# Stage C split in two with a PSUM bank of its own, new orders of the stages, and turned probabilities by identity products

## The chip, the cores and the metric

The kernel runs on one core of a Trainium2 chip. The metric is the device time of one execution in microseconds. Every engine of the core has its own queue and works it off in order: TensorE (PE, with its weight loads as PEld), VectorE (DVE), ScalarE (ACT), GpSimd (POOL), and SyncE (SP), which only issues DMAs.

## The reference

The input is 32 batches of 256 rows of 128 numbers (fp32). Four layers follow, each added to its input after a layer norm:

```python
x = x + quantum_attention(layernorm(x))   # stages A and C
x = x + ffn(layernorm(x))                 # stage B: silu(x Wg) * (x Wu), Wd; 384 hidden
x = x + causal_attention(layernorm(x))    # stages E and D: 16 heads of 8
x = x + experts(layernorm(x))             # 8 experts, the 64 best rows of each batch, 512 hidden
```

The quantum attention works within a row: q, k and v (8 heads of 16 complex numbers each) are normed and turned, q and k go through three entangling gates, their 8 x 8 products per row give four circuits of probabilities `softmax(g |q k|^2)`, the square roots of these weight v, and the absolute value of each result is clipped to 1e-6 to 1 before the output product:

```python
amps = sqrt(probs + 1e-12)
weighted = einsum('bsij,bsjd->bsid', amps, v)
co = clip(abs(weighted), 1e-6, 1) * sign(weighted)
y = sum_over_circuits(sup_w * co) @ W_out.T + b_out
```

## The kernel before

A batch is two tiles (T = 2) of 128 rows. Every stage is a Python generator for each engine (`vector_a`, `tensor_e` and so on), and each `yield` in it ends a piece. `together` takes the generators of the stages of one pass and steps them in the order of a string: in `PE_ORDER = "E4A1E1..."` four pieces of E are issued, then one of A, and so on. There is one string for each engine. The main loop (`sequences`) is a software pipeline: a pass holds stage A of batch b, C of b-1, B of b-2, and E and D of b-3. As there are 32 batches, 28 passes lie in the loop, some fill it before and three drain it; in the last, part of the expert layer's start is mixed in. The experts follow.

What the stages do, with the lines that matter:

- A: norm, transposes of the normed rows (L740), qkv product (L745) into both banks of `pa`, its square and copy by ScalarE (L702, L703), norm powers by GpSimd (L663), the gates by VectorE, ScalarE and GpSimd (L542 to L566, L671, L676), v (L577).
- C: signs of v (L588 to L590), products of q and k (L597 to L608, with L683 on GpSimd), softmax over 8 (L613 to L622, exponents L720), square root (L727, which loads another table of ScalarE than the exponents). v and the square roots go out to DRAM and come back spread (`send_values` to `spread_amps`). The weighted sum (`wsum`, L762) is 64 small products, half into each bank of `pa`; then the absolute value (L732), the clip (L650, L652), the output product (L769, eight fp32 products) and the addition of x0 to x1 (L634).
- B: norm, transposes (L984, L985), gate and up products of three chunks (L992, L993) into `pa`, tanh (L898), two operations of VectorE (L801, L802), the down products (L1001), x2 (L808). Chunks 0 and 1 are handled together, each in a bank, chunk 2 alone.
- E: transposes of the normed x2 (L1011), qkv (L1016, L1018), then for each pair of the 16 heads the scores (L1033, L1036, L1039, into `pd`), their max by VectorE (L822, L823), and for each head the exponents (L935, L936), the turn of the 128 x 384 probabilities by three transposes into the bank `pb` (L1048), its copy (L943), and for every four heads the values (L1058, L1060) into `pc`. At the end ScalarE copies `pc` to `o_raw` (L958).
- D: transposes of `o_raw` (L1084), division by the sums (L832, L833), transposes, output product (L1093), x3 (L842), norm, transposes (L1098), the router's logits (L1103) and their softmax.

The bank `pa` (two of the eight) serves A, B and C in turn: C's `wsum` waits for B's x2 of the batch before and for A's qkv copies, A waits for x1, B for A's copies. `pd` is used by scores and by D: the second scores of a batch wait for the logits of the batch before to be read. The turns share `pb`: turn s waits for the copy of turn s-1 and for the exponents of s.

## Time and profile before

| | us |
|---|---|
| median of 3 runs | 2394.31 |
| lowest, highest | 2393.43, 2396.03 |
| profiled execution | 2397.09 |
| its span | 2395.3 |
| TensorE, VectorE busy | 1690.9, 1663.7 |
| ScalarE, GpSimd busy | 1288.6, 1224.9 |
| mean granted clock of TensorE | 0.775 |

The span is the time from the first to the last instruction of the profiled execution. The granted clock is a share of 2.4 GHz; at any moment it is 0.5 (1.2 GHz) or 1.0, so 0.775 means 45% of the time at the lower level. A row of a group gives line, engine, operation, what it writes and reads, shapes, count, then the busy time, the mean length of one in ns, and the idle time of the engine before it with what ended it. A timeline row gives start and length in us, and in brackets the idle time before it.

### The profile page before, as it was taken

What the parts mean: (1) busy time and instruction counts of PE and PEld (TensorE: products, weight loads), DVE (VectorE), ACT (ScalarE), POOL (GpSimd) and SP (SyncE); (2) the same over time, 40 slices, a digit from 0 to 9 for tenths busy, and PEclk for the clock granted to TensorE, in tenths of its full rate; (3) what the DMA queues carried; (4) which work ended last, traced back from release to release, by engine and by line L of the source; (5) the groups of instructions that cost most, each with busy time, mean ns of one, the idle gap of its engine ahead of it and who ended that gap; (6) DMA issues with size and microseconds to landing.
All of it is one profiled execution on the core that took longest, in us unless ns stands there. A gap on an engine that the chain in (4) does not pass through costs nothing.

```text
span 2395.3 us, 42691 instructions
## 1 busy us (share of the span) xinstructions
PE 1690.9 (71%) x14047; PEld 1180.4 (49%) x14047; DVE 1663.7 (69%) x3113; ACT 1288.6 (54%) x2982; POOL 1224.9 (51%) x1169
## 2 busy tenths in 40 slices
PE   1267777777777777777777777786777777967590
PEld 0145545545555555555555554554555544745470
DVE  8788787888788878888888888878887641301020
ACT  2256566666566666665666666666666545423230
POOL 4544444454454444444444444444444115888787
PEclk6668787778777777877887787778777767989795
DMA  3001100001011001000000010001000001233233
GB/s 101 20 19 23 23 22 22 22 22 26 18 26 25 22 20 25 22 22 22 22 22 22 22 24 22 22 22 23 23 22 20 21 9 43 44 43 40 46 36 33
DMA packets 211006, 64.69 MB, mean 27 GB/s; under 512 B 147591, under 2 KB 202768, under 8 KB 210961
## 3 DMA queue, kind: packets, MB, share of 16 engines
q1 hardware_dynamic: 188386, 47.31, 8.6%
q0 software_dynamic: 22528, 16.79, 5.1%
q8 instruction: 27, 0.44, 0.1%
q14 instruction: 19, 0.15, 0.0%
q10 hardware_dynamic: 46, 0.00, 0.0%
HBM read 34.70 MB, written 29.36 MB: 27 GB/s over the span
## 4 chain that ended last, share of the span: by engine, by line
PE 39%; DVE 23%; issue 13%; POOL 13%; ACT 9%; DVEq 1%; DMA 0%; POOLq 0%; ACTq 0%
POOL out_x L1260 7%; PE pb L1048 6%; PE pa L769 5%; DVE arena L823 4%; DVE arena L603 3%; PE pd L1039 3%; PE pa L992 3%; PE pd L1036 3%; POOL arena L1250 2%; PE pa L993 2%; PE pc L1058 2%; ACT arena L943 2%; POOL arena L498 2%; PE pa L1001 2%; DVE arena L601 2%
## 5 line engine op out<-in xcount | busy, mean ns | idle before, releaser
L1048 PE MATMUL pb<-ident,arena 128*128 128x128 f32 x1536 | 328.9, 333 | 209.5 <-ACT arena L943 197.3
L663 POOL TENSOR_TENSOR arena<-arena,neg_half 128x32 f32<-128x32 f32 x64 | 265.0, 4159 | 272.4 <-DVE arena L532 272.4
L1048 PEld LDWEIGHTS pb<-ident,arena 128*128 128x128 f32 x1536 | 202.0, 166 | 368.6 <-ACT arena L936 217.1
L943 ACT ACTIVATE arena<-pb 128x384 f32<-128x384 f32 x512 | 252.3, 493 | 160.5 <-PE pb L1048 157.8
L671 POOL TENSOR_TENSOR arena<-state,c_cross 128x448 f32<-128x448 f32 x128 | 146.7, 1167 | 345.7 <-DVE state L555 218.4
L936 ACT ACTIVATE arena<-pd,arena 128x256 f32<-128x256 f32 x512 | 246.4, 481 | 0.0
L935 ACT ACTIVATE arena<-pd,arena 128x128 f32<-128x128 f32 x512 | 190.1, 371 | 98.5 <-DVE arena L823 96.0
L1260 POOL DMA_INDIRECT out_x<-arena x128 | 202.4, 1581 | 39.0 <-issue 38.1
L495 POOL TENSOR_TENSOR arena<-arena,eps_t 128x2 f32<-128x2 f32 x128 | 47.7, 373 | 307.9 <-DVE arena L856 178.9
L1308 DVE TENSOR_TENSOR arena<-pa,arena 128x512 f32<-128x512 f32 x32 | 22.1, 692 | 251.6 <-PE pa L1349 231.4
L822 DVE TENSOR_REDUCE arena<-pd 128x2 f32<-128x256 f32 x256 | 107.4, 420 | 109.1 <-PE pd L1039 107.2
L1039 PE MATMUL pd<-arena 32*128 32x256 f32 x1024 | 175.2, 422 | 0.0
L823 DVE TENSOR_REDUCE arena<-pd 128x2 f32<-128x512 f32 x256 | 174.0, 680 | 0.0
L1322 ACT ACTIVATE arena<-pd,b 128x512 f32<-128x512 f32 x128 | 87.9, 687 | 132.3 <-PE pd L1338 132.3
L603 DVE TENSOR_REDUCE arena<-arena 128x128 f32<-128x2048 f32 x64 | 145.8, 2279 | 0.1
L1250 POOL DMA_INDIRECT arena<-xn_scratch,arena x128 | 123.2, 963 | 41.0 <-issue 38.6
L1036 PE MATMUL pd<-arena 32*128 32x128 f32 x1024 | 139.4, 352 | 0.0
L683 POOL TENSOR_TENSOR arena<-arena,state 128x1024 f32<-128x1024 f32 x64 | 132.8, 2076 | 3.5 <-DVE arena L597 3.5
L1033 PE MATMUL pd<-mask_qk,ident_b 128*128 128x256 bf16 x512 | 110.5, 302 | 26.9 <-ACT arena L920 26.9
L602 DVE TENSOR_TENSOR arena<-arena,state 128x1024 f32<-128x1024 f32 x64 | 126.9, 1983 | 1.2
L992 PE MATMUL pa<-arena,w_gate_t 128*128 128x256 f32 x192 | 87.2, 549 | 56.3 <-DVE arena L802 55.8
L769 PE MATMUL pa<-w_out_t,arena 128*128 128x128 f32 x512 | 116.3, 420 | 12.3 <-DVE arena L652 11.7
(244 smaller groups left out, 4243.0 us busy)
## 6 DMA issues: line engine op xcount, KB each, us to landing
arena<-v_rows_scratch SPq DMA_DIRECT2D x512, 8.0 KB
amps_scratch<-arena SPq DMA_DIRECT2D x32, 256.0 KB, 2.0
arena<-amps_scratch SPq DMA_DIRECT2D x32, 256.0 KB, 3.3
x_land<-in_L_attn_query SPq DMA_DIRECT2D x32, 128.0 KB, 2.1
arena<-in_L_attn_query SPq DMA_DIRECT2D x32, 128.0 KB, 2.1
v_rows_scratch<-arena SPq DMA_DIRECT2D x32, 128.0 KB, 1.9
out_x<-x SPq DMA_DIRECT2D x32, 128.0 KB, 1.8
xn_scratch<-xn_d SPq DMA_DIRECT2D x32, 128.0 KB, 1.8
```

What stands on the lines that cost most here:

```text
L603: yield from L(v.tensor_reduce(gram[:, t, 0:2, :].rearrange("p k n -> p (k n)"), prod[:, :, :].rearrange("p k (n d) -> p (k n) d", d=HD), ...
L663: g.tensor_tensor(of_tile(rnorm)[:, :, c], of_tile(ssq)[:, :, c], of_tile(neg_half)[:, :, c], ALU.pow).then_inc(S("a_rnorm"), 1)
L769: mm = pe.matmul(pa[:, t, 0:128], clipped[:, t * DQ + d, :], w_out_t[:, d, :], start=(d == 0), stop=(d == DQ - 1))
L823: v.tensor_reduce(n_max[:, 1, 2 * n:2 * n + 2], pd[:, s, 128:384], AX, ALU.min).then_inc(S("b_m"), 1)
L935: act.activation(p[:, 0:128], bank[:, 0:128], ACT.Exp, bias=n_max[:, 0, s:s + 1], scale=-1.0)
L936: act.activation(p[:, 128:384], bank[:, 128:384], ACT.Exp, bias=n_max[:, 1, s:s + 1], scale=-1.0)\
L943: act.activation(p_t[:, s % 8, :], pb[:, 0:384], ACT.Copy).then_inc(S("b_pt"), 1)
L1036: pe.matmul(o[:, 0:128], q_m[rows_of, r, 0:P], k_t[rows_of, 0:P], start=False, stop=True, skip_group_check=True)
L1039: mm = pe.matmul(o[:, 128:384], q_m[rows_of, r, P:2 * P], k_t[rows_of, :], start=False, stop=True, skip_group_check=True)
L1048: mm = pe.transpose(pb[:, j * P:j * P + P], p_raw[:, s % 3, j * P:j * P + P], ident[:, :])
L1250: gp.indirect_dma_start(x_rows[m][:, e, :], None, written.rearrange("b n e -> (b n) e"), bass.IndirectOffsetOnAxis(ap=chosen_row[:, c:c + ...
L1260: gp.indirect_dma_start(out.rearrange("b n e -> (b n) e"), bass.IndirectOffsetOnAxis(ap=chosen_row[:, c:c + 1], axis=0), y_exp[:, (NX * g ...
```

## The change

Stage C ends behind the square root. The rest of it (`wsum`, absolute value, clip, output product, x1) becomes stage F, which runs one pass later, in the same pass as B of the same batch. `pa` is divided: its second bank (`c_bank`) belongs to F alone, its first (`ab_bank`) to A and B. With one bank each, some things go one after the other: the qkv products and their copies tile by tile, the halves of `wsum` (the second waits for the clip of the first), the three chunks of gate and up, and all down products stand behind the third chunk. All order strings are new; in TensorE's the first half of `wsum` opens a pass, the output product stands among the first turns, and D ends the pass. On SyncE the load of x0 waits for the x1 of the batch before, now a pass later. The tiles `mag` and `clipped` move within the arena, so the expert layer's first copy waits for the last `amps_out`. In stage E the three transposes of a turn become three fp32 products with the identity matrix. The diff, cut to its core (the same substitution of banks and of the counts of semaphores recurs in the parts left out; SyncE's sequence is otherwise only regrouped):

```diff
--- before.py
+++ after.py
@@ -43,21 +43,22 @@
...
-DVE_C_STEPS = 18
-DVE_B_STEPS = 12
+DVE_C_STEPS = 16
+DVE_F_STEPS = 2
+DVE_B_STEPS = 13
...
-POOL_ORDER = "A1C1B1C1A2C1A4D1B1D1"
-ACT_ORDER = "E7A1E1A1E3A1B1E6B1E6B1E5A1C1E2C1E4C1A1E3B1E3A1D1C1D1C1D1B1D1"
-PE_ORDER = "E4A1E1A1E3B1E7B1E12B1E3B1D3C2D2C1"
-DVE_ORDER = "C1A1C1A1C2B1C1B1E2C2A1C1E1C1E1C1A1C1E1C2E1C1A1C3E1A1C3A2B1E1B1A3B2A1D2B1A1D3A1B1A1B1C4D2A1D2A1C1"
+POOL_ORDER = "A1C1F1B1C1A5D1A1B1D1"
+ACT_ORDER = "E2F1E5A1E2F1A1E1A1E5A1E3B1E2B1E2B1E4C1E4A1E2B1E1C1E5A1E1C1E1B1D1A1D2B1D1"
+PE_ORDER = "F1E3F1E1A1E1A1E2F1E1A1E6B1E1B1E7B1E8B1D3B1D2"
+DVE_ORDER = "C2A1F2A1C5E1C1F2E1C1E1C1F1B2A2E1C1E1C3E1C2B1C1E1B1A4B1E1A1C3A1B1A2D2A1B2D3B3A1D2A2D1A1D1"
...
+        mag = first("mag", [P, 2, 512])
+        clipped = first("clipped", [P, T * DQ, P])
...
+        ab_bank, c_bank = pa[:, 0, :], pa[:, 1, :]
...
+        def vector_f(v, b):
+            count_f[0] = 0
             for h in range(2):
                 yield from vector_clip(v, b, h)
                 yield
...
-            v.tensor_tensor(x1[:, :, :], x0[:, :, :], pa[:, :, 0:128], ALU.add).then_inc(S("x1_ready"), 1)
-            assert count_c[0] == DVE_C_STEPS, count_c[0]
+            v.tensor_tensor(x1[:, :, :], x0[:, :, :], c_bank[:, 0:256].rearrange("p (t n) -> p t n", t=T), ALU.add)\
+                .then_inc(S("x1_ready"), 1)
...
+        def gpsimd_f(g, b):
             g.wait_ge(S("x0_in"), 16 * b + 16)
...
+            for t in range(T):
+                if t == 0 and not (isinstance(b, int) and b == 0):
+                    act.wait_ge(S("a_venc"), b)
+                act.wait_ge(S("a_qkv"), 2 * b + t + 1)
+                act.activation(qkv_sq[:, t * 384:t * 384 + 384], ab_bank[:, 0:384], ACT.Square).then_inc(S("a_sq"), 1)
+                act.activation(qkv[:, t, :], ab_bank[:, 0:384], ACT.Copy).then_inc(S("a_qkvb"), 1)
+                yield
...
+        def scalar_f(act, b):
             for h in range(2):
                 act.wait_ge(S("a_wsum"), 2 * b + h + 1)
-                act.activation(mag[:, h, :], pa[:, h, :], ACT.Abs).then_inc(S("a_mag"), 1)
+                act.activation(mag[:, h, :], c_bank, ACT.Abs).then_inc(S("a_mag"), 1)
...
-            if not (isinstance(b, int) and b < 2):
-                pe.wait_ge(S("x1_ready"), b - 1)
+            if not (isinstance(b, int) and b < 3):
...
-                pe.wait_ge(S("a_qkvb"), b + 2)
+                if t:
+                    pe.wait_ge(S("a_qkvb"), 2 * b + t)
+                pe.matmul(ab_bank[:, 0:384], xnt_a[:, t * P:t * P + P], w_qkv_t[:, :], start=True, stop=True).then_inc(S("a_qkv"), 1)
+                yield
...
+        def tensor_f(pe, b):
             if not (isinstance(b, int) and b == 0):
-                pe.wait_ge(S("x2_ready"), b)
+                pe.wait_ge(S("x1_ready"), b)
             pe.wait_ge(S("v_spread"), 16 * XG * b + 16 * XG)
...
+                if h:
+                    pe.wait_ge(S("a_clip"), 2 * b + 1)
...
-                    mm = pe.matmul(pa[:, t, 0:128], clipped[:, t * DQ + d, :], w_out_t[:, d, :], start=(d == 0), stop=(d == DQ - 1))
+                    mm = pe.matmul(c_bank[:, t * P:t * P + P], clipped[:, t * DQ + d, :], w_out_t[:, d, :], start=(d == 0), stop=(d == DQ - 1))
...
-            for h, (cs, banks_of) in enumerate(FFN_PARTS):
-                v.wait_ge(S("b_tanh"), 2 * b + h + 1)
-                yield from L(v.scalar_tensor_tensor(tanh_g[:, cs, :], tanh_g[:, cs, :], 1.0, pa[:, banks_of, 0:256], ALU.add, ALU.mult))
-                v.tensor_tensor(hid_t[:, cs, :], tanh_g[:, cs, :], pa[:, banks_of, 256:512], ALU.mult).then_inc(S("b_hid"), 1)
+            for c in range(NCH):
+                v.wait_ge(S("b_tanh"), NCH * b + c + 1)
+                yield from L(v.scalar_tensor_tensor(tanh_g[:, c, :], tanh_g[:, c, :], 1.0, ab_bank[:, 0:256], ALU.add, ALU.mult))
+                v.tensor_tensor(hid_t[:, c, :], tanh_g[:, c, :], ab_bank[:, 256:512], ALU.mult).then_inc(S("b_hid"), 1)
                 yield
...
-                pe.wait_ge(S("a_qkvb"), b + 3)
+                pe.wait_ge(S("a_qkvb"), 2 * b + 6)
...
-                if c == 2:
-                    yield
-                    pe.wait_ge(S("b_hid"), 2 * b + 1)
-                pe.matmul(pa[:, c % 2, 0:256], w_gate_t[:, c * P:c * P + P], xnt_b[:, :], start=True, stop=True)
-                mm = pe.matmul(pa[:, c % 2, 256:512], w_up_t[:, c * P:c * P + P], xnt_b[:, :], start=True, stop=True)
                 if c:
-                    mm.then_inc(S("b_gu"), 1)
+                    pe.wait_ge(S("b_hid"), NCH * b + c)
+                pe.matmul(ab_bank[:, 0:256], w_gate_t[:, c * P:c * P + P], xnt_b[:, :], start=True, stop=True)
+                pe.matmul(ab_bank[:, 256:512], w_up_t[:, c * P:c * P + P], xnt_b[:, :], start=True, stop=True).then_inc(S("b_gu"), 1)
+                yield
+            pe.wait_ge(S("b_hid"), NCH * b + NCH)
             for c in range(NCH):
-                if c == 2:
-                    yield
-                    pe.wait_ge(S("b_hid"), 2 * b + 2)
                 for t in range(T):
-                    mm = pe.matmul(pa[:, 1, t * P:t * P + P], hid_t[:, c, t * P:t * P + P], w_down_t[:, c, :],
+                    mm = pe.matmul(ab_bank[:, t * P:t * P + P], hid_t[:, c, t * P:t * P + P], w_down_t[:, c, :],
                                    start=(c == 0 and t == 0), stop=(c == NCH - 1), skip_group_check=True)
             mm.then_inc(S("b_ffn"), 1)
             yield
...
-                for j in range(3):
-                    mm = pe.transpose(pb[:, j * P:j * P + P], p_raw[:, s % 3, j * P:j * P + P], ident[:, :])
+                for j in range(0, 3):
+                    mm = pe.matmul(pb[:, j * P:j * P + P], p_raw[:, s % 3, j * P:j * P + P], ident[:, :], start=True, stop=True)
                 mm.then_inc(S("b_p_read"), 1)
...
+            if h == 0:
+                v.wait_ge(S("amps_out"), 16 * B)
...
-            pe.wait_ge(S("x1_ready"), B)
+            pe.wait_ge(S("x1_ready"), B - 1)
...
-                together(eng, stages, {"A": b, "C": b - 1, "B": b - 2, "E": b - 3, "D": b - 3}, order)
...
+                together(eng, stages, {"A": b, "C": b - 1, "F": b - 2, "B": b - 2, "E": b - 3, "D": b - 3}, order)
...
+        LAST_BUT_ONE = {"F": B - 1, "B": B - 1, "E": B - 2, "D": B - 2}
...
+                send(sp, b - 1)
                 sync_d(sp, b - 3)
-                load_x0(sp, b)
-            send_values(sp, B - 2)
...
+            together(g, stages, LAST_BUT_ONE, POOL_ORDER)
             gpsimd_numbers(g)
-            together(g, stages, LAST_BUT_ONE, POOL_ORDER)
```

## Rows read from the trace of the kernel before

**Rows 1.** The page, part 1: busy time, share of the span, instructions.

```profile
PE 1690.9 (71%) x14047; PEld 1180.4 (49%) x14047; DVE 1663.7 (69%) x3113; ACT 1288.6 (54%) x2982; POOL 1224.9 (51%) x1169
```

**Rows 2.** Windows: passes; us, busy by engine (instructions), granted clock, DMA share, GB/s.

```profile
192.30:1844.00 1651.70, 1236.34 (x11033) 860.02 (x11034) 1362.84 (x2520) 1028.50 (x2464) 781.89 (x785) 0.78 0.10 22
...
1076.00:1137.40 61.40, 46.69 (x395) 32.93 (x396) 48.68 (x90) 36.80 (x89) 27.22 (x29) 0.75 0.09 21
...
1900.30:1956.80 56.50, 45.21 (x391) 31.64 (x392) 28.12 (x89) 27.15 (x72) 6.24 (x17) 0.74 0.02 6
```

**Rows 3.** Chain of waits in two passes: start us, us, what.

```profile
1028.97 3.50 PE pa L769 x16
...
1067.89 1.22 PE pa L992 x2
1069.11 0.85 PE pa L993 x2
1069.96 1.71 PE pa L1001 x8
```

**Rows 4.** Windows: head and body of one pass, then shorter stretches; columns as before.

```profile
1017.30:1036.87 19.57, 12.69 (x185) 10.26 (x186) 13.60 (x44) 8.01 (x21) 8.83 (x16) 0.83 0.07 20
1036.87:1076.00 39.13, 30.01 (x211) 19.25 (x209) 35.08 (x46) 28.64 (x69) 20.10 (x14) 0.79 0.11 23
1028.80:1032.40 3.60, 3.60 (x18) 3.60 (x19) 1.95 (x6) 0.63 (x2) 0.24 (x1) 0.53 0.00 0
1032.50:1036.90 4.40, 3.08 (x22) 2.03 (x20) 3.58 (x18) 2.51 (x9) 2.23 (x5) 1.00 0.10 30
...
1923.80:1936.90 13.10, 12.14 (x64) 7.50 (x66) 7.60 (x24) 8.29 (x23) 0.00 (x0) 0.51 0.01 2
```

**Rows 5.** Timeline of TensorE; the last two at the lower clock, as the first.

```profile
1006.64 1.08 PE L1058 MATMUL pc<-arena,v_one 128*32 128x256 f32 x8
...
1020.39 0.71 PE L1093 MATMUL pd<-w_o,arena 128*128 128x128 f32 x4 [0.47 <-ACT arena L963]
...
1021.03 2.13 PE L762 MATMUL pa<-arena 128*32 128x64 f32 x128
...
1056.58 0.55 PE L1048 MATMUL pb<-ident,arena 128*128 128x128 f32 x3
...
1059.40 0.55 PE L1048 MATMUL pb<-ident,arena 128*128 128x128 f32 x3
...
1923.84 0.90 PE L1048 MATMUL pb<-ident,arena 128*128 128x128 f32 x3 [0.71 <-ACT arena L936]
...
1928.23 0.90 PE L1048 MATMUL pb<-ident,arena 128*128 128x128 f32 x3
```

**Rows 6.** Groups by form, whole span, TensorE: count, busy us, mean ns, idle before.

```profile
L1048 PE MATMUL pb<-ident,arena 128*128 128x128 f32 x1536 | 328.9, 333 | 209.5 <-ACT arena L943 197.3 <-ACT arena L936 12.2
...
L1349 PE MATMUL pa<-w,arena 128*128 128x128 f32 x1024 | 121.9, 279 | 0.0
...
L769 PE MATMUL pa<-w_out_t,arena 128*128 128x128 f32 x512 | 116.3, 420 | 12.3 <-DVE arena L652 11.7
```

**Rows 7.** Timeline of ScalarE and VectorE in one pass.

```profile
1008.63 1.18 ACT L727 ACTIVATE arena<-arena,tiny 128x512 f32<-128x512 f32 x1
...
1032.60 0.42 DVE L634 TENSOR_TENSOR arena<-arena,pa 128x256 f32<-128x256 f32 x1 [1.57 <-PE pa L769]
...
1036.87 0.42 DVE L822 TENSOR_REDUCE arena<-pd 128x2 f32<-128x256 f32 x1 [0.66 <-PE pd L1039]
```

**Rows 8.** Groups by form, whole span, ScalarE and VectorE.

```profile
L602 DVE TENSOR_TENSOR arena<-arena,state 128x1024 f32<-128x1024 f32 x64 | 126.9, 1983 | 1.2
...
L601 DVE TENSOR_TENSOR arena<-state,arena 128x1024 f32<-128x1024 f32 x64 | 87.8, 1371 | 0.1
...
L727 ACT ACT_TABLE_LOAD x32 | 41.1, 1283 | 0.6
...
L802 DVE TENSOR_TENSOR arena<-arena,pa 128x256 f32<-128x256 f32 x32 | 13.5, 422 | 1.1
```

More of the change, by code:

```diff
@@ L508, in build @@
         link_c, count_c = chain("dve_c", DVE_C_STEPS)
+        link_f, count_f = chain("dve_f", DVE_F_STEPS)
         link_b, count_b = chain("dve_b", DVE_B_STEPS)
@@ L744, in tensor_a @@
             for t in range(T):
-                mm = pe.matmul(pa[:, t, 0:384], xnt_a[:, t * P:t * P + P], w_qkv_t[:, :], start=True, stop=True)
-            mm.then_inc(S("a_qkv"), 1)
-            yield
-        def tensor_c(pe, b):
-            if not (isinstance(b, int) and b == B - 1):
-                pe.wait_ge(S("a_qkvb"), b + 2)
+                if t:
[3 more added lines that the diff above has]
+        def tensor_f(pe, b):
             if not (isinstance(b, int) and b == 0):
-                pe.wait_ge(S("x2_ready"), b)
+                pe.wait_ge(S("x1_ready"), b)
             pe.wait_ge(S("v_spread"), 16 * XG * b + 16 * XG)
@@ L761, in tensor_c @@
                     for q in range(NQ):
-                        mm = pe.matmul(columns(pa[32 * q:32 * q + 32, h, :])[:, g, :, :, :],
+                        mm = pe.matmul(columns(c_bank[32 * q:32 * q + 32, :])[:, g, :, :, :],
                                        amps_t[:, n, :], of_row[:, :, :, DQ * q:DQ * q + DQ], start=True, stop=True)
@@ L979, in tensor_b @@
             if not isinstance(b, int):
-                pe.wait_ge(S("a_qkvb"), b + 3)
+                pe.wait_ge(S("a_qkvb"), 2 * b + 6)
             elif b + 3 <= B:
-                pe.wait_ge(S("a_qkvb"), b + 3)
+                pe.wait_ge(S("a_qkvb"), 2 * b + 6)
             pe.wait_ge(S("b_xn"), 4 * b + 2)
-            pe.transpose(pa[:, 0, 0:128], xn_b[:, 0, :], ident[:, :])
-            pe.transpose(pa[:, 0, 128:256], xn_b[:, 1, :], ident[:, :]).then_inc(S("b_xnt"), 1)
+            for t in range(T):
+                mm = pe.transpose(ab_bank[:, t * P:t * P + P], xn_b[:, t, :], ident[:, :])
+            mm.then_inc(S("b_xnt"), 1)
             yield
@@ L1391, in pieces_of @@
         def pieces_of(order):
-            runs = order.replace("A", " A").replace("B", " B").replace("C", " C").replace("D", " D").replace("E", " E").replace("S", " S").split()
+            runs = order.replace("A", " A").replace("B", " B").replace("C", " C").replace("D", " D").replace("E", " E").replace("F", " F").replace("S", " S").split()
             return "".join(r[0] * int(r[1:]) for r in runs)
```

92 lines of the change are left out of this document (39 added, 53 removed).

## Prediction

> **What bounds the kernel now.** I read the page first [rows 1]: no engine is full; VectorE is busy 69% of the span, TensorE 71%. The windows from one copy of `o_raw` (L958, once a batch) to the next come second [rows 2]. The 28 full passes take 1651.7 us, 58.99 each, at a mean granted clock of 0.78. The pass of 61.4 us holds 48.68 of VectorE's work and has the clock at 0.75; a draining pass in which VectorE has only 28.12 to do still lasts 56.5. So VectorE's sum is not the bound. The chain of waits shows what is [rows 3]: a ring through stages E and D of one batch. It runs from the `o_raw` copy through D's products and norm to the logits (L1103), then through 3.50 us of stage C's output product (L769), which only stands in TensorE's queue ahead of the next batch's first transpose (L1011), then through scores, max, exponents, sixteen turns and values to the next copy.
>
> I cut a pass in two [rows 4]. The head, from the copy to the next batch's first max (L822), is 19.57 us, the body from there to the next copy 39.13; VectorE works 13.60 and 35.08 in them.
>
> **The clock.** From 1923.8 to 1936.9 TensorE works 12.14 of 13.10 us and is granted 0.51, the lower level (1.2 GHz) [rows 4]. That stretch holds turns, scores and values: transposes, and products on 32 rows or into 32 columns. Stage C's output products, on the full array, stand at 0.53, and right behind them the grant is 1.00 (2.4 GHz). I read from this that work of the second kind is followed by a rise and turns as they are now are not. A body at 0.79 has (1 - 0.79)/0.5 = 42% of its time at the lower level.
>
> The Trainium skill, page "TensorE: Matmul & The Clock Gate", section "Part 4: PE-mode transpose", says that a transpose doesn't count as busy for this clock. By that rule the stretch at 0.51 had to stay low, and the trace agrees.
>
> **The turn (L1048).** Three transposes take 0.55 us at 2.4 GHz (fast, below) and 0.90 at 1.2 GHz (slow) [rows 5]. From turn to turn over a pair with its scores it is 1059.40 - 1056.58 = 2.82 fast and 1928.23 - 1923.84 = 4.39 slow; at 42% slow the mean is 3.48. An fp32 product is two instructions where a transpose is one: 512 for 32 x 8 products at L769, 1536 for 32 x 48 transposes at L1048 [rows 6]. So a turn becomes six instructions. Four at 2.4 GHz take 0.71 [rows 5]; with 0.28 for the first (the mean length in the expert stream at that clock, L1349) each further one adds 0.14, and six take 1.00. That stream as a whole runs at 121.9/1024 = 0.12 each, which gives 0.87 [rows 6]. Sixteen at 1.2 GHz take 3.50 on the chain, 0.22 each [rows 3]; six with the first's length of 0.42 make 1.5. The extra is 0.32 to 0.45 fast, and I take 0.38, between rows equally near; slow it is 0.6. All sixteen turns lie on the ring, since one bank (`pb`) makes turn, copy and turn follow one another. A fast pair becomes 2.82 + 0.76 = 3.58 against 3.48 now: eight pairs, +0.8 us, if the clock stays high.
>
> The Trainium skill, page "Perfetto Trace Analysis", section "Transposes", speaks against this edit: a logical transpose should be a transpose, not a matmul. By that rule there is only a loss, 16 x 0.38 to 16 x 0.6, 6 to 10 us a pass. The rows allow that if the clock stays where it is; that is rival (1).
>
> **Other terms of the body.** A time at 1.2 GHz becomes one at 2.4 GHz as 0.90 becomes 0.55 in a turn, a factor of 0.6. Values: L1058's eight instructions take 1.08 slow [rows 5], L1060's half of the columns about 0.6; four such groups, 42% of the time, save 4 x 0.42 x 0.67 = 1.1. Gate and up of one chunk are 1.22 + 0.85 = 2.07 slow [rows 3], 1.25 fast. Two chunks stay in the body, -0.7; the third goes behind the last values, where TensorE waits for the `o_raw` copy anyway, -1.6. The first down products (1.71 [rows 3]) go into D, where `wsum` (2.13 [rows 5]) stood beside D's norm: -1.7, and back on the path if that cover fails. The output product comes in: +2.2 (16 x 0.12 to 16 x 0.14 and the first's length; 3.5 if slow). ScalarE's square root takes 1.18 [rows 7] with a table load of 1.28 before it [rows 8] and another for the next exponent, 3.74 in mid-body. Now it follows the last turn's copy, beside the values, and the reload falls into D: worth 0 to 2.1. The chain names neither, as TensorE has gate, up and down to do in that stall, so I take -1.0. Sum: 0.8 - 1.1 - 0.7 - 1.6 - 1.7 + 2.2 - 1.0 = -3.1, a body of 36.0.
>
> VectorE's part is the other limit. The new order puts two more of stage C's long pieces into the head (L601 and L602, 1.37 and 1.98 on the mean; L602 could be as short as L601) and both operations of the third chunk (0.42 each) [rows 8], and takes out a norm, one clip and the x1 addition, five short operations that I put at 0.42 each as well: +1.5 to +2.1. With 1.5, 35.08 - 1.5 = 33.6 stay in the body, and the smaller FFN chunks add a few tenths. That fits under 36.0.
>
> **The head.** The wait for L769 (1.57) and 0.66 before the first max go [rows 7]; 1.5 of VectorE's work comes. Two waits are added: x2 stands behind all of the down products instead of a third, and half of `wsum` (1.1) stands before L1011. I take 0.8 for both, as L1011 also waits for E's norm. 19.57 - 2.23 + 1.5 + 0.8 = 19.6, and 0.4 more because VectorE's order leaves hardly a gap there: 20.0. The other moves I cost at nothing. `wsum` now waits at the start of a pass for data whose square root ends near the end of the pass before; all of D (TensorE's way to the logits, 11.7 us by [rows 3, 4]) covers the two DMAs. If that fails, E stands behind it in TensorE's queue. The second half of `wsum` gets a new wait, for VectorE's first clip; the second scores and stage A stand behind it in TensorE's queue. That clip has five pieces of stage C between itself and the first max, so the scores are there in time. On SyncE the x0 load moves behind the same sends and waits for an x1 that is made early in a pass; x0 is next wanted a pass later. On GpSimd the bias addition moves ahead of the norm, before its long powers. VectorE gets one new wait, for the last `amps_out` ahead of the rows' copy in a draining pass, behind which its max of E is queued; that DMA was sent a pass before. ScalarE's smaller copies cost it a few tenths of a us, on an engine with 36.80 of 61.40 [rows 2].
>
> **Sum.** 20.0 + 36.0 = 56.0, and 0.5 for the beat of pass and clock: 56.5 against 58.99, -2.5 x 28 = -70. In the draining passes (0.74) slow pairs of 4.39 become 3.58; two of the three have most of their body slow, and I take -10 in all. The start and the expert part stay. The profiled execution took 2397.09 (span 2395.3); 2397.1 - 80 = 2317, and it was 2.8 above the median: 2315.
>
> **Rivals.** (1) The clock doesn't stay high. At 0.79 a pair costs 3.48 + 2 x (0.58 x 0.38 + 0.42 x 0.6) = 4.42, the body 39.1 + 7.5 + 2.9 - 1.6 - 1.7 - 1.0 = 45.2, and a pass 65.2, in all about 2565. Between it goes by the line: at 0.90 the body is 40.4, and the time 2445. It decides at 0.94; above, the change wins. For it: VectorE's long pieces leave TensorE waiting in mid-body, and what it does then is mostly scores and values. Against it: six full-array instructions in every turn. (2) The single bank. FFN chunks now hand over three times a pass instead of twice, qkv twice instead of once, each through ScalarE or VectorE. If these two hand-overs come late by as much as the wait for L769 did (1.57 each), 3.1 eats the 2.5: about 2395. (3) VectorE becomes the only bound, with half of its 10 idle us a pass gone: 54.0, 2255. (4) The products come out as the same single instructions and the clock stays: only the moves are left, about 1 us a pass, 2365.
>
> **Chances.** Forecast 0.50; (1) near 0.90, 0.20, and with an unchanged clock 0.06; (2) 0.13; (3) 0.08; (4) 0.03. The range 2260 to 2465 leaves out the unchanged clock, a part of (1) and half of (3). Faster by over 0.2% (what a measurement of this kernel can tell): the forecast, (3), (4) and a little of (2), 0.63; within 0.2% 0.07; slower 0.30.
>
> **What would show it.** L1048's successor x3072; a granted clock above 0.94 in the bodies and TensorE no busier than now; L769's successor gone from behind the logits; `o_raw` copies 56 to 57 us apart; the first max 20 us behind the copy. Wrong it would be if the clock in the bodies stays under 0.94, if the sum of VectorE's waits for `x1` and the first max grows, or if TensorE waits for `amps_t`.

## The result and the profile after

The changed kernel takes 2458.45 us (median of 8 runs, 2455.26 to 2463.32), the kernel before beside it 2392.46 us (8 runs). The ratio is 1.0278, 95% interval 1.0265 to 1.0292: slower by 2.8%, where 2315 us and a faster kernel were forecast. The time lies inside the range of 2260 to 2465 only because a part of rival (1) was in it.

The page of the changed kernel, part 1, answers to [rows 1]:

```profile
PE 1879.0 (76%) x15583; PEld 1390.7 (56%) x15583; DVE 1725.6 (70%) x3177; ACT 1292.2 (52%) x3078; POOL 1250.4 (51%) x1169
```

TensorE has 188 us more of work, VectorE 62 more. Of VectorE's increase 50 us lie in one small operation, L535, which took 0.18 us on the mean before (L532) and takes 1.74 now; it is back at 0.25 in the run with the early max below. The trace shows why it is long: it runs beside GpSimd's product L691 of the second tile and ends with it:

```profile
1138.26 2.05 POOL L691 TENSOR_TENSOR arena<-arena,state 128x1024 f32<-128x1024 f32 x1
1138.51 1.84 DVE L535 TENSOR_SCALAR arena<-arena 128x48 f32<-128x48 f32 x1
```

In this run it starts beside L691 in 30 of 32 batches and takes 1.67 to 1.95 us; in the other two it takes 0.19. It lies in the part of the pass behind turn 2, whose length is the same with and without it (below), so it isn't what made the kernel slower.

Windows of the changed kernel (us, busy time by engine, granted clock), answering to [rows 2, 4]: the 28 full passes, one pass, its head up to the first max, its body, and three stretches of the pass.

```profile
186.40:1900.30 1713.90, 1410.95 (x12376) 1051.28 (x12376) 1421.30 (x2577) 1031.69 (x2550) 806.08 (x784) 0.81 0.10 21
...
1101.50:1162.90 61.40, 50.61 (x442) 37.73 (x442) 50.72 (x93) 36.81 (x92) 28.76 (x28) 0.81 0.10 21
1101.50:1123.50 22.00, 16.25 (x188) 12.12 (x188) 18.10 (x41) 10.06 (x24) 12.16 (x18) 0.69 0.20 52
1123.50:1162.90 39.40, 34.36 (x254) 25.61 (x254) 32.62 (x53) 26.75 (x68) 16.60 (x11) 0.87 0.04 4
1118.10:1124.80 6.70, 3.88 (x86) 2.46 (x86) 6.60 (x8) 3.21 (x10) 5.92 (x6) 1.00 0.12 39
1124.90:1135.00 10.10, 9.64 (x40) 7.84 (x41) 7.07 (x9) 4.78 (x14) 0.00 (x0) 0.50 0.13 13
1135.10:1162.90 27.80, 24.62 (x216) 17.67 (x214) 24.15 (x41) 21.64 (x54) 15.92 (x10) 1.00 0.00 0
```

A pass is 1713.9 / 28 = 61.21 us against 58.99. That is 62 us of the 66 by which the spans differ; the three draining passes take 11 more, and the first copy of `o_raw` comes 6 earlier. From the third on, 26 passes are alike to 0.1 us, and the clock has the same pattern in each, where before the passes varied from 56.8 to 61.5. So one pass tells for all 26. The head is 22.0 where I had 20.0, the body 39.4 where I had 36.0. And the body has one stretch of 10.1 us in which TensorE works 9.64 us, at the lower level throughout; behind it the clock stays high.

The timeline of VectorE at the end of this head, with start and length:

```profile
1119.21 1.23 DVE L604 TENSOR_TENSOR arena<-state,arena 128x1024 f32<-128x1024 f32 x1
1120.47 3.13 DVE L605 TENSOR_TENSOR arena<-arena,state 128x1024 f32<-128x1024 f32 x1
1123.52 0.41 DVE L833 TENSOR_REDUCE arena<-pd 128x2 f32<-128x256 f32 x1
...
1132.67 1.22 DVE L605 TENSOR_TENSOR arena<-arena,state 128x1024 f32<-128x1024 f32 x1
```

GpSimd in the same time:

```profile
1120.45 2.06 POOL L691 TENSOR_TENSOR arena<-arena,state 128x1024 f32<-128x1024 f32 x1
```

And TensorE, with the idle time before an instruction in brackets:

```profile
1119.47 0.60 PE L1047 MATMUL pd<-arena 32*128 32x256 f32 x4
...
1122.26 0.44 PE L752 MATMUL pa<-ident,arena 128*128 128x128 f32 x2
1125.36 1.65 PE L1056 MATMUL pb<-ident,arena 128*128 128x128 f32 x6 [2.65 <-ACT arena L947]
...
1128.18 1.49 PE L1056 MATMUL pb<-ident,arena 128*128 128x128 f32 x6
...
1131.61 3.67 PE L782 MATMUL pa<-w_out_t,arena 128*128 128x128 f32 x16
1135.12 0.83 PE L1056 MATMUL pb<-ident,arena 128*128 128x128 f32 x6
```

Read together: the scores for the first max (L833) end at 1120.1, but two amplitude products stand ahead of the max in VectorE's queue. The second (L605) takes 3.13 us beside GpSimd's product of the same size (L691), and 1.22 a few us later, when GpSimd has nothing to do. So the max starts at 1123.52, and TensorE idles 2.65 us, from 1122.70, before the first turn (L1056). The grant falls within that gap, at 1124.8, and turns 0 and 1 (1.65, 1.49), the qkv product of the first tile, the third scores and the output product (3.67) all run at the lower level. ScalarE waits 5.06 us there for turn 2. The change itself put the max there. In the kernel before, it stood ahead of both amplitude products and started 19.57 us behind the copy, at 1036.87 [rows 4, 7]; the same two products followed it (its timeline):

```profile
1038.99 1.22 DVE L601 TENSOR_TENSOR arena<-state,arena 128x1024 f32<-128x1024 f32 x1
1040.24 3.10 DVE L602 TENSOR_TENSOR arena<-arena,state 128x1024 f32<-128x1024 f32 x1
...
1049.31 1.21 DVE L602 TENSOR_TENSOR arena<-arena,state 128x1024 f32<-128x1024 f32 x1
```

So the collision was there before, behind the max, and the second tile's L602 was free of it then too.

The first two passes of the changed kernel have the late max too. TensorE idles 1.88 and 2.69 us ahead of turn 0 in them and the grant falls, but it is back after some 3 us instead of 10; they take 58.2 and 58.3 us. The low stretch of the second of them:

```profile
268.20:271.40 3.20, 2.88 (x9) 2.19 (x10) 3.17 (x5) 2.15 (x6) 0.00 (x0) 0.50 0.20 21
```

So whatever a gap does to the clock, it doesn't by itself make the 10 us.

Two of the waits, one of VectorE and one of ScalarE (total us, times, longest); before:

```profile
ACT arena L943 <- PE pb L1048: 157.8, 216, 3.4
...
DVE arena L822 <- PE pd L1039: 107.2, 114, 5.4
```

and after:

```profile
ACT arena L954 <- PE pb L1056: 267.7, 238, 5.5
...
DVE arena L833 <- PE pd L1047: 107.1, 75, 5.9
```

The max's own wait didn't grow, as it is VectorE's queue that makes it late; ScalarE's wait for the turns grew by 110 us.

### The profile page after: what moved, and what is told of

It is laid out like the page before. It is cut to its first block and busy times, and to the rows that moved or that the text cites. A ratio compares the mean times of both kernels' runs of the same rounds, so it can differ in the third digit from the quotient of the medians.

```text
span 2461.7 us, 46118 instructions
## 1 busy us (share of the span) xinstructions
PE 1879.0 (76%) x15583; PEld 1390.7 (56%) x15583; DVE 1725.6 (70%) x3177; ACT 1292.2 (52%) x3078; POOL 1250.4 (51%) x1169
## 5 line engine op out<-in xcount | busy, mean ns | idle before, releaser
L1056 PE MATMUL pb<-ident,arena 128*128 128x128 f32 x3072 | 506.1, 306 | 139.9 <-ACT arena L947 78.6
L1056 PEld LDWEIGHTS pb<-ident,arena 128*128 128x128 f32 x3072 | 428.3, 208 | 272.4 <-issue 156.4
L679 POOL TENSOR_TENSOR arena<-state,c_cross 128x448 f32<-128x448 f32 x128 | 174.5, 1383 | 275.7 <-DVE state L558 193.0
L833 DVE TENSOR_REDUCE arena<-pd 128x2 f32<-128x256 f32 x256 | 106.7, 417 | 107.2 <-PE pd L1047 107.1
L1047 PE MATMUL pd<-arena 32*128 32x256 f32 x1024 | 166.8, 404 | 0.0
L606 DVE TENSOR_REDUCE arena<-arena 128x128 f32<-128x2048 f32 x64 | 145.3, 2271 | 0.1
L605 DVE TENSOR_TENSOR arena<-arena,state 128x1024 f32<-128x1024 f32 x64 | 137.0, 2141 | 1.2
L1044 PE MATMUL pd<-arena 32*128 32x128 f32 x1024 | 134.4, 341 | 0.0
L691 POOL TENSOR_TENSOR arena<-arena,state 128x1024 f32<-128x1024 f32 x64 | 132.6, 2072 | 2.2 <-DVE arena L600 2.2
L1365 PEld LDWEIGHTS pa<-w,arena 128*128 128x128 f32 x1024 | 122.0, 198 | 7.2 <-issue 7.2
L775 PE MATMUL pa<-arena 128*32 128x64 f32 x4096 | 99.5, 267 | 30.8 <-DMA arena<-amps_scratch 23.5
```

The costliest lines, as they stand in the source:

```text
L606: yield from L(v.tensor_reduce(gram[:, t, 0:2, :].rearrange("p k n -> p (k n)"), prod[:, :, :].rearrange("p k (n d) -> p (k n) d", d=HD), ...
L679: ins = g.tensor_tensor(gate_r[:, c, :, :], st[:, 1 - c, :, HD:E], c_cross[:, l, 0:GW].unsqueeze(1).broadcast_to([P, 4, GW]), ALU.mult)
L1047: mm = pe.matmul(o[:, 128:384], q_m[rows_of, r, P:2 * P], k_t[rows_of, :], start=False, stop=True, skip_group_check=True)
L1056: mm = pe.matmul(pb[:, j * P:j * P + P], p_raw[:, s % 3, j * P:j * P + P], ident[:, :], start=True, stop=True)
L1365: mm = pe.matmul(o, h_act[:, e % 2, f, m * P:m * P + P], w2[:, e, f, :], start=(f == 0), stop=(f == NF - 1))
```

## The experiments

All times are medians of four runs beside the kernel before on the same chip (2392.99 to 2394.95 us); "a pass" is the mean of the 28. In these kernels the passes differ from each other by 1 to 6 us, so a timeline shows one pass; where the means over the 28 say something else, they stand beside it.

**The two halves of the change, each alone.** First the changed kernel with the transposes back:

```diff
-mm = pe.matmul(pb[:, j * P:j * P + P], p_raw[:, s % 3, j * P:j * P + P], ident[:, :], start=True, stop=True)
+mm = pe.transpose(pb[:, j * P:j * P + P], p_raw[:, s % 3, j * P:j * P + P], ident[:, :])
```

> The changed kernel with the turns put back to transposes; split stages, single bank and orders stay. Theory P (the products' own length is what was lost): a turn costs 0.55 / 0.90 us again where the products took 0.83 to 0.94 at the higher clock and 1.49 to 1.65 at the lower; 16 turns give back 16 x 0.3 = 5 us of TensorE a pass, of which the chain through the turn and ScalarE's copy feels most: the pass falls from 61.44 to about 57, the time to 2458 - 28 x 4 = about 2345 us. Theory S (the single bank and the orders lost it): the pass stays within 1 us of 61.44, time 2430 to 2470 us. Theory C (only the products hold the clock up, and without them it falls): the granted clock of a pass falls from 0.81 to under 0.78 and the time stays above 2458 us.

Measured: 2324.76 us, ratio 0.9711 (0.9691 to 0.9730), a pass 56.30 (one of the four runs took 2361.33, the others 2321.48 to 2326.25). Theory P's number, nearly (2345). Stage F, the single banks and the orders are together worth -69 us without the products; theory S, my rival (2), is out as an explanation of the slowdown. Theory C had the clock right (0.77 in the passes) and the time wrong.

Then the reverse, the kernel before with the same line turned the other way:

> The kernel before with one edit, products in place of the transposes of the turn. Theory P: a turn costs 0.3 us more at the higher clock, 0.6 more at the lower; 5 to 7 us of TensorE a pass, of which 2 to 5 reach the end: 2392 + 28 x 3.5 = about 2490 us, TensorE busy some 170 us more. Theory S: the products are nearly free in the old order, 2380 to 2410 us. Theory C: the granted clock rises by 0.04 or more over the run and the time falls below 2392, to 2340 us or so.

Measured: 2421.68 us, ratio 1.0106 (1.0082 to 1.0130), a pass 59.58 against 58.99. All its passes in one window:

```profile
191.90:1860.00 1668.10, 1266.69 (x12377) 958.43 (x12378) 1360.33 (x2520) 1034.34 (x2465) 783.06 (x785) 0.90 0.10 22
```

The clock goes from 0.78 [rows 2] to 0.90, and the time goes up. None of the three theories had this time: P said 2490, S 2410 at the most, C less than before. The products do raise the clock's share, and the time is longer all the same. They cost 28 us in the old order and 134 in the new one, so something in the new order multiplies their price.

The run with transposes points at what. With the max as late there, turn 0 comes as late (23.9 us behind the copy on the mean, 23.8 with products), but the clock ahead of it is lower (0.52 on the mean from 10 to 20 us behind the copy, 0.68 with products), and TensorE idles 0.5 us at the most ahead of turn 0 where it idles 2.65 with products. I read it so: with products TensorE is done sooner with what stands ahead of turn 0, and the late max makes an idle gap of that. The price has two parts: from turn 0 to turn 2 a pass takes 9.5 us with products and 7.0 with transposes, and from there to the next copy 27.9 and 25.4.

**The first max.** One piece of VectorE's order moved in the changed kernel: the max goes between L604 and L605.

```diff
-DVE_ORDER = "C2A1F2A1C5E1C1F2E1..."
+DVE_ORDER = "C2A1F2A1C4E1C2F2E1..."
```

> The changed kernel with one move on VectorE: the first maximum of a pass goes ahead of the amplitude product that took 3.13 us just before it. If the head of a pass (22.0 us from one copy of the output to the first maximum's successor) carries through to the pass, the pass falls by 2 us and the time by 28 x 2 = 56, to about 2402 us. If the pass is held by its clock pattern (26 passes alike to 0.1 us at 61.44), the 2 us turn up as a longer wait or a lower clock later in the pass and the time stays at 2450 to 2460 us.

Measured: 2305.41 us, ratio 0.9629 (0.9612 to 0.9646), a pass 55.70. I expected 56 us at the most and got 153. VectorE's timeline in this run (the copy before it is at 962.15):

```profile
979.82 1.23 DVE L604 TENSOR_TENSOR arena<-state,arena 128x1024 f32<-128x1024 f32 x1
980.97 0.42 DVE L833 TENSOR_REDUCE arena<-pd 128x2 f32<-128x256 f32 x1
...
981.90 2.30 DVE L605 TENSOR_TENSOR arena<-arena,state 128x1024 f32<-128x1024 f32 x1
```

TensorE's:

```profile
983.09 0.83 PE L1056 MATMUL pb<-ident,arena 128*128 128x128 f32 x6
...
987.63 2.05 PE L782 MATMUL pa<-w_out_t,arena 128*128 128x128 f32 x16 [0.80 <-DVE arena L660]
989.80 0.68 PE L1056 MATMUL pb<-ident,arena 128*128 128x128 f32 x4
```

And the stretch from 978.6 to the next copy:

```profile
978.60:1017.70 39.10, 33.92 (x340) 24.59 (x340) 35.44 (x58) 29.71 (x77) 21.90 (x16) 1.00 0.05 10
```

The gain of 5.9 us in this pass has two parts. From the copy to turn 0: 20.94 against 1125.36 - 1101.50 = 23.86, so 2.9. From turn 0 to turn 2: 6.71 against 9.76, so 3.0; the same instructions, with the clock at 1.00 instead of 0.50. From turn 2 to the next copy it is 27.9 against 27.8: nothing else changed. Over the 28 passes the same three parts are 21.8, 6.0 and 27.9 us on the mean against 23.8, 9.5 and 27.9, so 2.0 of the gain lie ahead of turn 0 and 3.5 between turns 0 and 2.

**Is it the idle TensorE that costs the clock?** In the two runs above the idle time and the late max go together. Here the max stays late and only TensorE's idle time is filled: products of the identity with itself, overwritten at once, ahead of the second scores, which had time to spare.

```diff
+if n == 1:
+    for _ in range(5):                     # 2 in the second run
+        for _, o in heads_of:
+            pe.matmul(o[:, 0:128], ident[:, :], ident[:, :], start=True, stop=True, skip_group_check=True)
```

> The changed kernel with ten more fp32 products of 128 columns (identity by identity, overwritten at once) on TensorE ahead of the second pair of scores, where it stood idle for 2.65 us before the first turn; nothing waits for them but scores that had 3 us to spare. If it is the idle TensorE ahead of the first turn that drops the clock to its lower level for the 10.2 us around the first turns and the output product, the filler holds the clock, turn 0 to turn 2 falls from 9.8 us towards the 6.8 of the run with the early maximum, the pass from 61.4 to 58.5 and the time to about 2375 us although TensorE does more work. If the low stretch has another cause, the time stays at 2458 us or rises by up to 28 x 1.

Measured: 2375.67 us, ratio 0.9916 (0.9900 to 0.9933), a pass 58.17. TensorE's timeline, where the copy is at 1000.13 and the turn has line 1060:

```profile
1019.70 2.50 PE L1043 MATMUL pd<-ident 128*128 128x128 f32 x20
...
1023.96 0.94 PE L1060 MATMUL pb<-ident,arena 128*128 128x128 f32 x6 [0.32 <-ACT arena L947]
...
1027.92 2.05 PE L782 MATMUL pa<-w_out_t,arena 128*128 128x128 f32 x16
1029.81 0.83 PE L1060 MATMUL pb<-ident,arena 128*128 128x128 f32 x6
```

Two windows of the same pass:

```profile
1003.40:1016.90 13.50, 11.18 (x96) 8.94 (x96) 10.53 (x34) 4.40 (x11) 4.89 (x12) 0.50 0.23 49
1017.30:1057.60 40.30, 36.21 (x360) 26.87 (x360) 35.80 (x56) 29.03 (x76) 21.36 (x14) 1.00 0.05 10
```

In this pass turn 0 starts where it did, 23.83 us behind the copy; turn 2 now comes 5.85 us later instead of 9.76. The forecast of 2375 for this run was made from the clock alone, and its number came out in part by luck: on the mean of the 28 passes turn 0 to turn 2 fell further than forecast, from 9.5 to 5.6 us, and turn 0 came 0.9 later, as in 9 passes the low stretch of the head lasts longer. In none of the 28 do the first turns have a low stretch of their own. So it is shown that the fall in front of the first turns comes from TensorE standing idle there, and that filling the gap is worth 83 us. 640 more instructions on TensorE make the kernel faster, and its busy time falls, from 1879.0 to 1834.8.

> The changed kernel with four identity products ahead of the second pair of scores, where the run with the filler had ten. If what matters is how long TensorE stands idle ahead of the first turn (2.65 us without, none with ten), four leave 1.5 us of it: the low stretch at the first turns stays in some passes and goes in others, and the time lies between the two, 2390 to 2450 us. If the gain came from something else in that run, such as the later second scores, it scales or vanishes: 2376 or 2458.

Measured: 2368.70 us, ratio 0.9895 (0.9878 to 0.9911), a pass 58.02. Four products are as good as ten, and my "between the two" was wrong: they leave 1.0 us of idle time in half of the passes and none in the others, and in none of the 28 do the first turns have a low stretch of their own (turn 0 to turn 2 takes 5.6 us on the mean, and turn 0 comes 0.8 later than without filler). There are stages in between all the same, in other runs: the next two below have the fall in some passes, and for some 3 us.

**Why is the max late?** GpSimd's product L691 cut in the loop to one head of eight (the result then isn't the reference's):

```diff
-g.tensor_tensor(by_pair(prod_third[:, t, :]), over_j(q_both[:, t, :]), ...
+i = slice(0, 1) if t == 0 and not isinstance(b, int) else slice(0, NH)
+g.tensor_tensor(by_pair(prod_third[:, t, :])[:, i], over_j(q_both[:, t, :])[:, i], ...
```

> The changed kernel, where GpSimd's amplitude product of the first tile multiplies one head of eight in the loop, so that its output isn't the reference's; it takes about a fifth of a us instead of 2.06. If VectorE's 3.13 us are due to the collision with it, that product takes 1.2 to 1.6 us, the first maximum comes at 20.3 to 20.8 us instead of 22.3, the first turn at 22 instead of 23.8, and the low stretch at the first turns goes: 1.9 + 3.0 us a pass, about 2320 us. If the collision is only with the output's clip or another engine's work, it stays 3.1 us and the time 2450 us or more.

Measured: 2324.83 us, ratio 0.9721 (0.9705 to 0.9737). The group of L605 (count, busy us, mean ns), first in the changed kernel:

```profile
L605 DVE TENSOR_TENSOR arena<-arena,state 128x1024 f32<-128x1024 f32 x64 | 137.0, 2141 | 1.2
```

and with GpSimd's product cut:

```profile
L605 DVE TENSOR_TENSOR arena<-arena,state 128x1024 f32<-128x1024 f32 x64 | 90.9, 1421 | 1.2
```

VectorE's own work didn't change, and it is 46 us shorter: the collision is shown. In 7 of the 28 passes the clock still falls ahead of turn 0, for some 3 us, where TensorE idles 1.0 to 1.2 us. The Trainium skill, page "GPSIMD Engine Reference", section "1. Specifications", says that GpSimd shares VectorE's way to SBUF and contends with it when VectorE reads two inputs from there; L605 does, and the runs agree.

The traces say more than that the two collide. Wherever L605 (L602 before) starts while L691 (L683) runs, in all of the runs here, it ends 1.08 to 1.09 us after that product, however much of it was left; where GpSimd does nothing beside it, it takes 1.21 to 1.23. L535, which reads a single tensor, ends 0.04 to 0.05 us after L691 when it starts beside it. The reduction L606, of 128 x 2048 numbers, takes 2.25 to 2.29 us beside L691 or not. So the first two wait out GpSimd's product, and the reduction doesn't. It goes the other way too: the bias sum (L697), which starts beside L605 in the changed kernel, takes 1.70 us there, and 0.73 in the next run below, where it goes ahead of L691. In the pass of that run looked at, L691 starts beside L605 instead, and takes 3.02 us where it took 2.06.

The same collision avoided with all work kept: GpSimd's sum of x0 and the bias goes ahead of L691.

```diff
-POOL_ORDER = "A1C1F1B1C1A5D1A1B1D1"
+POOL_ORDER = "A1F1C1B1C1A5D1A1B1D1"
```

> The changed kernel with one move on GpSimd: the bias sum of the residual goes ahead of its first amplitude product, which starts 18.9 us after the copy and ran beside VectorE's amplitude product (3.13 us there, 1.23 alone). If it is that pair that slows VectorE, the product is met later and the first maximum comes 1 to 2 us earlier; the idle time ahead of the first turn shrinks and with it the low stretch of the clock goes, the time falls to 2310 to 2380 us. If the bias sum slows VectorE's product as much (it took 1.70 us in its place), the first maximum stays at 22.3 us and the time at 2440 to 2470 us.

Measured: 2339.76 us, ratio 0.9772 (0.9756 to 0.9788). L605 took 1.8 us in every pass, and turn 0 came 22.4 us behind the copy on the mean (21.8 in one pass looked at). In 16 of the 28 passes the clock still falls ahead of turn 0, for some 3 us, behind idle time of 0.6 to 1.4 us. With the early max and the cut product this is the third way to a gain of 119 to 153 us, by taking the delay from in front of the first turn.

**Do they add?** The swap together with the early max, once with products and once with transposes:

> The same with products in the turn. Each move alone took 153 and 119 us off the changed kernel. If both act through one thing, the idle TensorE ahead of the first turn and the low stretch behind it, they do not add: 2290 to 2310 us. If the collision has a cost of its own, the two add in part: 2270 us or less.

> Transposes in the turn, the first maximum early and GpSimd's bias sum ahead of its first amplitude product. The first maximum no longer waits for VectorE's contended product here, so the swap can only help the second one: the product took 1.58 us and the reduction behind it 2.29 beside GpSimd. If the collision still costs on the path to the second maximum, that comes 0.5 to 1 us earlier and the time is 2225 to 2240 us; if VectorE's 47.5 us a pass and the low clock of the head set the pass, 2245 to 2260 us.

Measured: 2332.91 us (0.9746, 0.9729 to 0.9764) and 2282.21 us (0.9548, 0.9525 to 0.9571). Both are about 28 us slower than without the swap, which neither expectation had. The swap's gain came through the late max. These two runs don't say what avoiding the collision would be worth with the max early, as the swap doesn't avoid it there: L691 now starts later, right beside the moved L605, which takes 2.7 us on the mean of the passes instead of 1.9 (with transposes 2.4 instead of 1.8). With products the second max then comes 25.9 us behind the copy instead of 25.2, and in 12 of the 28 passes the clock falls between turns 1 and 2, where TensorE idles (1.47 us ahead of the output product in the one looked at). Turn 0 to turn 2 takes 7.1 us on the mean instead of 6.0, 31 us over the 28: about the loss.

**Where the output product stands.** It goes behind the fourth pair of scores, and the x1 addition with its followers behind the fourth max:

```diff
-PE_ORDER = "F1E3F1E1A1E1A1E2F1E1A1E6B1..."
+PE_ORDER = "F1E3F1E1A1E1A1E3A1E2F1E4B1..."
-DVE_ORDER = "...E1C1F1B2A2E1C1E1C3..."
+DVE_ORDER = "...E1C1A2E1F1B2C1E1C3..."
```

> The changed kernel with the output product moved one turn and one pair of scores further down TensorE's order, and VectorE's residual sum and its following two steps moved behind the fourth maximum with it. It took 3.67 us between turns 1 and 2 of each pass, at the lower clock, and ScalarE idled 5.06 us there. If its place in the lower stretch costs, it now takes about 1.8 us in the higher one and the pass loses 2 to 3 us of ScalarE's idle time: 2458 - 28 x 2 = about 2400 us. If what costs is that the clock is at its lower level for 10 us of the body wherever TensorE's work lies, the idle time only moves and the time stays within 10 us of 2458.

Measured: 2459.50 us, ratio 1.0283 (1.0258 to 1.0308): the second theory's number, not its reason. In a pass of 60.4 us, turn 0 to turn 2 fell to 4.6 us at the higher clock (5.2 on the mean) and the product took 2.05, but from turn 2 to the next copy it takes 31.8 us on the mean instead of 27.9, of which the product itself is 2.05. In that pass later maxima came late, and a low stretch of some 3 us lay behind turn 2. I take this for the effect of the work moved on VectorE; two things were moved at once, so the run doesn't show it. It does say that the clock's share is no measure: 0.85 and 0.81 in the passes, and the same time.

**Transposes and the early max together.**

> Both single edits together: the turns put back to transposes and the first maximum ahead of the contended amplitude product. Theory P (the products' length is lost on the chain): from turn 2 to the next copy of the output the passes took 27.8 us with products and 25.0 with transposes, and the move of the maximum gave 5.9 a pass, of which 3.0 at the head; so 54.7 - 3.1 = 51.6 to 53 us a pass, 2305 - 28 x 3 = 2190 to 2240 us. Theory C (the products keep the clock up, and the early maximum is worth as much as it is only with them): the granted clock falls from 0.86 to 0.79 or so and the time is 2280 us or more.

Measured: 2254.25 us, ratio 0.9412 (0.9396 to 0.9427), the fastest of all. Its 28 passes in one window:

```profile
179.60:1708.60 1529.00, 1229.76 (x11034) 829.20 (x11032) 1338.37 (x2576) 1026.22 (x2549) 808.77 (x784) 0.79 0.11 24
```

A pass is 54.61, above the 51.6 to 53 expected, and the time above the 2190 to 2240. The clock isn't at 1.00 in the body here (0.79 in the passes), and VectorE is busy 1338.37 / 1529.00 = 88% of the time, close to being the bound. Transposes don't keep the clock down by themselves; a stretch that begins at turn 0 (967.22):

```profile
966.80:986.80 20.00, 18.04 (x148) 11.91 (x147) 19.41 (x35) 15.27 (x42) 11.60 (x7) 1.00 0.06 7
```

Against the run with products and the early max (2305.41) the transposes are worth 51 us: 1.1 a pass, and 20 in the three draining passes. Before that comparison I had no price of the products free of the low stretch. The means of the passes split the 1.1: behind turn 0 the products take 2.6 us more, and turn 0 comes 1.5 us earlier (21.8 us behind the copy against 23.3), with the clock at 0.66 in the first 20 us behind the copy against 0.61. So in the head the higher clock does give time back, and less than the turns take.

> As the run with transposes and the early maximum, but the last four of the 16 turns of a pass are products. With products everywhere the clock stayed at its higher level up to the copy and 2.6 us past it; with transposes it fell 4.5 us before the copy. Four products cost 4 x 0.3 = 1.2 us of TensorE. If what they hold up is worth more (the output divided, the down products and the gate and up products at the higher clock), the time falls below that of the run with transposes alone by 10 to 40 us; if the products are only length, it is 28 x 0.5 = 15 us or more above it.

```diff
-    mm = pe.transpose(pb[:, j * P:j * P + P], ..., ident[:, :])
+    if s < 12:
+        mm = pe.transpose(pb[:, j * P:j * P + P], ..., ident[:, :])
+    else:
+        mm = pe.matmul(pb[:, j * P:j * P + P], ..., ident[:, :], start=True, stop=True)
```

Measured: 2262.64 us (0.9443, 0.9428 to 0.9459), 8 above. The clock rose from 0.80 to 0.85 over the run, and a pass is as long as it was (54.66). Neither of the two forecasts, 10 to 40 us below and 15 or more above, came true.

> The run with transposes and the early maximum, with seven more identity products of 128 columns on TensorE in two of its idle places of the head (1.2 us each, at the output's division and ahead of the last transposes). In the head the clock was at its lower level from about 5 to 22 us after the copy, and the q, k and v products took 2.07 + 1.06 us there on the path to the first maximum. If the filler keeps the clock up in the head, the first turn comes 1 to 3 us earlier and the time falls from 2254 to 2180 to 2220 us. If the clock still falls, the filler is only more work: 2250 to 2290 us.

```diff
+for _ in range(3):    # ahead of the transposes of the divided output; 4 ahead of those of xn_d
+    pe.matmul(pb[:, 0:128], ident[:, :], ident[:, :], start=True, stop=True, skip_group_check=True)
```

Measured: 2260.52 us (0.9440, 0.9425 to 0.9456), 6 above. The clock rose to 0.84 and the head was high for longer, but in the pass that I looked at (55.8 us; they range from 53.2 to 57.0) the low stretch only moved, to between 12 and 29 us behind the copy, over the first turns. Filler pays where it closes the gap ahead of work on the path, not anywhere.

> As the run with transposes and the early maximum, with one more step of VectorE's order moved: the reduction that takes 2.29 us beside GpSimd goes behind the second half's clip and the second maximum. ScalarE stood idle some 5 us between the second exponential and the third because the second maximum came out of VectorE at 26.4 us after the copy, while its scores were done at 20.8. If the head is held by VectorE's order, 2 to 3 us a pass more are gained, until VectorE's own 48.5 us a pass set the end: 2150 to 2200 us. If the output product, that stands ahead of turn 2, is what holds, under 1 us a pass.

```diff
-DVE_ORDER = "C2A1F2A1C4E1C2F2E1C1E1..."
+DVE_ORDER = "C2A1F2A1C4E1C1F2E1C2E1..."
```

Measured: 2277.86 us (0.9519, 0.9491 to 0.9547), 24 above. On the mean of the passes the second max came 1.6 us earlier, the third, behind the reduction that had been moved, 0.6 later, and from turn 2 to the next copy it took 0.9 us more. That the reduction takes 2.29 us because of GpSimd, as I had written, is wrong: it takes 2.25 to 2.29 in every run, beside GpSimd or not. The time is above the 2150 to 2200 us expected.

## Why the prediction was wrong

**The bound and the ring: right.** Without the products the moves are worth 2.7 us a pass (58.99 to 56.30), with the early max 4.4. L782 is gone from behind the logits.

**The head, 20.0: failed, by 2.0 us.** I took VectorE's added work from the means of L601 and L602 in [rows 8], at the lower end of 1.5 to 2.1 us, which puts L602 at L601's 1.37, and moved the first max by that sum. The mean of L602, 1.98, was a mixture: 1.2 alone and 3.1 beside GpSimd. In [rows 8] it stood beside 1.37 for an operation of the same size, and I noted only that it "could be as short". It took 3.13, 1.8 more than the term has for it. The piece with the long case now stands right ahead of the first max. With the max ahead of it the head was 18.8 (19.1 on the mean).

**The body, 36.0 with the clock high: failed, by 3.4 us.** With the clock high for the whole body, the run with the early max has 980.97 to 1017.70, 36.7. So the terms of the sum were about right. What failed is the reading of the clock from [rows 4], that work on the full array is followed by a rise. The 10.1 us at 0.50 hold two turns as products, qkv and the output product, 9.64 us of TensorE's work, and the clock stays down for the 10 us; it fell while TensorE stood idle for 2.65 us, a gap that the sum had at nothing. I asked what work raises the clock and not what gap drops it.

**The turn, 0.87 to 1.00 fast and 1.5 slow: right.** 0.83 to 0.94 and 1.49 to 1.65. So is the term for sixteen of them, +0.8 us a pass: 0.6 in the old order and 1.1 in the new one, where no low stretch comes with them. The warning of the Trainium skill, page "Perfetto Trace Analysis", section "Transposes", against a matmul for a logical transpose, which I had cited and set aside, is borne out in every pair of runs: 28, 51 and 134 us. The promised return, the clock, came in its share (0.78 to 0.90 in the old order) and hardly in the time. The output product is +2.05 fast and 3.67 slow, for 2.2 and 3.5.

**The rivals.** (1) is what happened, and it was the one to rank higher. With the clock of the body at 0.87 the line through its values at 0.79 and 0.90 gives a body of 41.7 and about 2478 us; 39.4 and 2458 were measured. I had its trigger in the wrong place: not long pieces in mid-body, but the one in front of the first turn. (2) is excluded as the cause of the slowdown by the run with transposes, which has the same banks. (3) is nearly reached, with VectorE at 88% and 54.6 us a pass, by a version with an order and turns other than the change's. (4) didn't happen: the turn's line has 3072 instructions.

**The moves at nothing.** They held in that TensorE's one wait for the amplitudes' DMA is as short as before (23.5 us against 25.2, once in the run). Of the signs that I named, the clock of the bodies was right and VectorE's waits were not: those for the max stayed at 107 us and those for x1 fell, from 54.0 to 42.8. They didn't show that the max came late.

What stays open: why the low stretch lasts 10 us in 26 passes and some 3 us in the first two, behind the same gap; why the passes settle into exactly that pattern; and why the clock in the head is low for a part of it in all versions.

## What to carry to other kernels

When a piece moves in an engine's order, look up how long that one instance takes with its new neighbours on the other engines; a group's mean hides a case of 1.2 us and one of 3.1, and it was enough to put it one place ahead of a max that everything waits for. A gap of 2 to 3 us on TensorE ahead of work on the critical path can cost more than its length, as here what followed ran at half the clock for 3 or 10 us: close it by order, or by a few harmless products. Don't judge by the clock's share: here it rose from 0.78 to 0.90 in a version that was slower.

## What was unexpected of the hardware

- A product of 128 x 1024 on VectorE takes 1.22 us alone and 3.13 beside one of the same size on GpSimd (2.06 us): it ends 1.08 to 1.09 us after GpSimd's ends, however much of that was left. Cutting GpSimd's took 46 us off VectorE's busy time of L605. An operation of 128 x 48 that takes 0.19 us alone takes up to 2.1 beside that product; a reduction of 128 x 2048 doesn't change.
- Four fp32 products of 128 columns a pass, in a gap, make a pass 3.2 us shorter; ten make it 3.0 shorter.
- The passes lock: 26 of them within 0.1 us, with the clock's pattern the same in each. A move of one piece by one place (2.0 us ahead of turn 0) was worth 5.5 us a pass, 153 in all.
